# Attention inversions at later steps, and a depthwise convolution moved from TensorE to VectorE

## Chip, cores and metric

The kernel runs on one core of a Trainium2 chip. The metric is the device time of one execution in microseconds (us), as a median over runs.

## What is computed

Four images of 64x64 tokens with 128 channels go through one network. Of its parts the change touches two.

In the first layer `x` is split by channels in halves. The right half goes through a 1x1 convolution with silu and then into the selective scan block:

```python
xz = jnp.einsum('bhwd,ed->bhwe', x, in_proj_w)      # 64 -> 256 channels
xh, z = jnp.split(xz, 2, axis=-1)                   # 128 each
xh = lax.conv_general_dilated(xh, dw_w, ..., feature_group_count=D_INNER) + dw_b   # 3x3, depthwise
xh = _silu(xh)                                      # then scanned in four directions; z becomes the gate
```

The left half goes through a 1x1 convolution, two full 3x3 convolutions of 64 channels with relu (c1, c2) and a 1x1 convolution (c3). The second layer is causal attention with eight heads, each row of the weighted sums divided by its softmax sum, and then a mixture of eight experts, two per token.

## The kernel before

The stages follow each other and share no time: `prepare` (weights), `conv_front`, `state_scan`, `conv_back`, `attention`, `experts`. Within a stage each engine runs its own program, written out by hand, and semaphores order them. An engine takes its instructions strictly in program order.

**conv_front** (L209 to L404) loops over the four images. A chunk is 512 tokens (8 rows of the image), eight chunks to an image. TensorE first transposes x (L305), VectorE copies the result to `x_ch` (L386). Then comes the first phase, one input projection a chunk (`ps_in`, L310), its silu on ScalarE into the two halves of `act_in` (L348), and on VectorE the writes into the padded images `pad_l` (L392) and `pad_r` (L395), each held twice, shifted by a row, so that a matmul covers two taps of a 3x3 kernel. Six products (`product`, L295) then make up a 3x3 convolution.

The second phase has eleven rounds g. Round g does on TensorE the six products of the depthwise convolution of chunk g with its input projection folded in (`ps_xh`, taps worked out in `prepare` at L148), the gate (`ps_gate`, L319), the six products of c1 for chunk g interleaved with the six of c2 for chunk g-2, and c3 for chunk g-3 (L338). Each float32 matmul shows as two instructions (passes). ScalarE takes each result out: silu to `dirs[0]` (L355), silu to `gate_sb` (L359), relu of c1 in two copies (L362), relu of c2 (L369), relu of c3 (L375). Every result has one PSUM buffer, so the waits (L316 to L326) hold a product back until the result before it is out:

```python
pe.wait_ge(c1_relu, first + g)
...
if 2 <= g < CHUNKS + 2:
    pe.wait_ge(c2_relu, first + g - 2)
```

After the last `dirs[0]` VectorE makes the three other directions (L399 to L403), and then turns to the next image. SyncE's queue stores the gate (L263) and the left half (L273) chunk by chunk, the four directions of 2 MB each (L265, L269, L275), and loads x of the next image (L253) once this one is transposed.

**attention** (L1210 to L1600) goes through 8 units (an image and a half of the heads). A unit has 8 query blocks, block i with 4(i+1) steps, 144 steps in all; the blocks begin at steps `STEPS` = 0, 4, 12, 24, 40, 60, 84, 112. A step x computes scores (L1388), their exp on ScalarE (L1489), and the weighted sum (L1436); beside them TensorE computes scores for later blocks (L1375), whose maxima VectorE takes (L1542), two a step. Both kinds of scores and their masks (L1365) share a ring of three PSUM slots in a fixed order (`RING_ORDER`), so an engine that stops soon stops the others.

When block i is summed, ScalarE copies the sums out (`copy_out`, L1496, into one of two halves of `o_sb`) and SyncE's queue runs `divide` (L1302 to L1316): it stores the row of sums, loads it again spread over partitions (`sums`, L1307), waits for VectorE's reciprocal (`invert`, L1566), stores and broadcasts it (L1309, L1313), waits for GpSimd's product (L1535), stores the result (L1316), then loads q of the next unit for this block (L1289) and k and v for the next (L1280, L1283), moves maxima where they are due (L1295 to L1299), and only then begins the next `divide`. VectorE runs `invert` at these steps; the first entry is the last block of the unit before, and entry k+1 is block k:

```python
INVERT_STEPS = [STEPS[1] + 1, STEPS[2] - 1] + [STEPS[i] + 3 for i in range(2, QBLOCKS)]
# 5, 11, 15, 27, 43, 63, 87, 115
```

## Time and profile before

| | us |
|---|---|
| median of 3 runs | 8576.29 |
| lowest and highest of them | 8565.38, 8578.05 |
| the profiled execution, its own time | 8561.77 |
| its span | 8559.8 |
| conv_front in it (first load of x to the next stage's first load) | 22.95 to 600.89 |
| busy share of it | TensorE 80%, VectorE 83%, ScalarE 60%, GpSimd 43% |
| attention in it (first load to the last inversion) | 4876.44 to 8028.24 |

The span is the time from the first to the last instruction of the profiled execution; 2 us lie around it. PE is TensorE, PEld its weight loads, DVE VectorE, ACT ScalarE, POOL GpSimd and SPq SyncE's queue. PEclk is TensorE's granted clock, 1.00 being 2.4 GHz and 0.50 being 1.2 GHz. In a timeline row the bracket at the end is how long the engine was idle before the row and what ended it; rows of the same kind that follow closely are merged, with their number as x.

### The profile page before, as it was taken

What the parts mean: (1) busy time and instruction counts of PE and PEld (TensorE: products, weight loads), DVE (VectorE), ACT (ScalarE), POOL (GpSimd) and SP (SyncE); (2) the same over time, 40 slices, a digit from 0 to 9 for tenths busy, and PEclk for the clock granted to TensorE, in tenths of its full rate; (3) what the DMA queues carried; (4) which work ended last, traced back from release to release, by engine and by line L of the source; (5) the groups of instructions that cost most, each with busy time, mean ns of one, the idle gap of its engine ahead of it and who ended that gap; (6) DMA issues with size and microseconds to landing.
All of it is one profiled execution on the core that took longest, in us unless ns stands there. A gap on an engine that the chain in (4) does not pass through costs nothing. (4 is left out here: it accounts for less than half of the span.)

```text
span 8559.8 us, 130326 instructions
## 1 busy us (share of the span) xinstructions
PE 6821.7 (80%) x41552; PEld 2527.7 (30%) x41584; DVE 7067.2 (83%) x6838; ACT 5128.5 (60%) x7567; POOL 3680.2 (43%) x1881
## 2 busy tenths in 40 slices
PE   7977777777777777777755479899898999989777
PEld 2322222222222222222222222232232223222344
DVE  2119999999999999999945588888798888879688
ACT  2335555555555555555535358787787878778522
POOL 0018888888888888898810000000000000000266
PEclk9989999999999999999977679999999999999999
DMA  3234444444444444444455510101101010101122
GB/s 105 74 127 168 170 168 160 168 170 168 160 168 170 166 160 170 168 168 161 168 182 186 174 28 19 36 19 32 29 24 31 24 31 18 35 27 27 41 68 65
DMA packets 405156, 905.59 MB, mean 106 GB/s; under 512 B 71866, under 2 KB 173114, under 8 KB 404554
## 3 DMA queue, kind: packets, MB, share of 16 engines
q1 hardware_dynamic: 404828, 900.88, 31.7%
q8 instruction: 247, 4.05, 0.2%
q14 instruction: 81, 0.66, 0.0%
HBM read 747.68 MB, written 152.99 MB: 105 GB/s over the span
## 5 line engine op out<-in xcount | busy, mean ns | idle before, releaser
L1542 DVE TENSOR_REDUCE at_top<-at_ring 128x2 f32<-128x1024 f32 (+2 forms) x2384 | 2615.6, 1129 | 356.4 <-PE at_ring L1365 228.2
L1489 ACT ACTIVATE at_weights<-at_ring,d 128x1024 f32<-128x1024 f32 (+3 forms) x2304 | 2384.0, 1041 | 595.5 <-PE at_ring L1388 376.7
L733 POOL TENSOR_TENSOR ss_drive<-ss_b_sb,ss_dx 128x1024 f32<-128x1024 f32 x1028 | 2409.6, 2356 | 397.8 <-DVE ss_h L827 364.0
L827 DVE TENSOR_TENSOR_SCAN ss_h<-ss_ps_decay,ss_carry,ss_drive 128x1024 f32<-128x1024 f32 x1025 | 2403.3, 2345 | 64.8 <-POOL ss_drive L733 60.1
L654 ACT ACTIVATE ss_ps_decay<-ss_delta,d 128x512 f32 (+1 forms) x2053 | 1399.3, 682 | 1375.5 <-DVE ss_h L827 1375.5
L539 PE MATMUL ss_ps_y<-ss_hc,c 128*128 128x512 f32 x4104 | 1984.5, 604 | 137.4 <-POOL ss_bc L782 137.4
L1535 POOL TENSOR_TENSOR at_o_out<-at_o_sb,at_inverse 128x512 f32<-128x512 f32 x64 | 81.3, 1270 | 3644.0 <-DMA at_inverse<-shares 3644.0
L1436 PE MATMUL at_ps_o<-at_weights,at_v_sb 128*32 128x256 f32 (+2 forms) x16896 | 1384.0, 400 | 14.7 <-ACT at_weights L1489 13.9
L836 DVE TENSOR_TENSOR ss_hc<-ss_h,ss_ps_c 128x1024 f32<-128x1024 f32 x1025 | 1251.9, 1221 | 78.5 <-PE ss_ps_c L529 40.5
L529 PE MATMUL ss_ps_c<-ss_bc,c 96*128 (+1 forms) x2052 | 634.4, 391 | 782.3 <-DVE ss_hc L836 761.9
L1375 PE MATMUL at_ring<-at_k_sb,at_q_sb 48*128 48x512 f16 (+3 forms) x4768 | 912.9, 381 | 178.7 <-DVE at_top L1542 48.5
L539 PEld LDWEIGHTS ss_ps_y<-ss_hc,c 128*128 128x128 f32 x4104 | 785.3, 193 | 824.1 <-issue 572.6
L1388 PE MATMUL at_ring<-at_q_sb,at_k_sb 51*128 51x512 f16 (+3 forms) x4612 | 876.3, 377 | 118.0 <-DVE at_top L1542 111.8
L529 PEld LDWEIGHTS ss_ps_c<-ss_bc,c 96*128 96x128 bf16 x2052 | 136.5, 98 | 1604.5 <-DVE ss_hc L836 1451.9
L1388 PEld LDWEIGHTS at_ring<-at_q_sb,at_k_sb 51*128 51x128 f16 x4612 | 222.3, 93 | 1073.4 <-DVE at_top L1542 619.6
L1436 PEld LDWEIGHTS at_ps_o<-at_weights,at_v_sb 128*32 128x32 f32 x16896 | 336.8, 109 | 489.2 <-issue 405.2
L1375 PEld LDWEIGHTS at_ring<-at_k_sb,at_q_sb 48*128 48x128 f16 x4768 | 233.0, 94 | 603.3 <-ACT at_weights L1489 416.4
L399 DVE COPY cf_dir<-cf_dir 128x4096 f32<-128x4096 f32 x4 | 15.2, 3798 | 354.6 <-ACT cf_dir L355 354.6
L1701 PE MATMUL ex_ps_e<-w,ex_xn_ch 128*128 128x512 f32 x512 | 265.1, 599 | 53.7 <-DVE ex_product L1845 52.0
L1365 PE MATMUL at_ring<-c 64*128 64x128 bf16 x4232 | 298.2, 221 | 0.0
L784 POOL MEMSET ss_carry<- 128x32 f32 x1 | 0.1, 124 | 566.0 <-POOLq L210 566.0
L1756 POOL TENSOR_TENSOR ex_half<-ex_product 128x512 f32<-128x512 f32 x128 | 161.8, 1264 | 184.8 <-DVE ex_product L1845 184.8
(195 smaller groups left out, 6213.6 us busy)
## 6 DMA issues: line engine op xcount, KB each, us to landing
ss_b_sb<-b_rows SPq DMA_DIRECT2D x1032, 512.0 KB, 3.7
cb_y<-scan_out SPq DMA_DIRECT2D x20, 2048.0 KB, 10.6
ss_x_in<-scan_in SPq DMA_DIRECT2D x66, 512.0 KB, 5.8
scan_in<-cf_dir SPq DMA_DIRECT2D x16, 2048.0 KB, 6.9
scan_out<-ss_y_sb SPq DMA_DIRECT2D x64, 512.0 KB, 5.9
ex_att<-attended SPq DMA_DIRECT2D x68, 256.0 KB, 2.8
at_v_sb<-values SPq DMA_DIRECT2D x65, 256.0 KB, 2.8
values<-cb_v_sb SPq DMA_DIRECT2D x64, 256.0 KB, 2.2
```

What stands on the lines that cost most here:

```text
L529: last = nc.tensor.matmul(ps_c[:, i * BANK:(i + 1) * BANK], select[:, n * P:(n + 1) * P], bc[:, ds(half(q) + i * BANK, BANK)], start=True, ...
L539: nc.tensor.matmul(ps_y[:, bank(i)], ident, hc[:, n % 2, bank(i)], start=False, stop=(n == STATES - 1)).then_inc(summed, 1)
L654: nc.scalar.activation(ps_decay[:, at:at + BANK], delta[:, ds(half(q) + i * BANK, BANK)], ACT.Exp, scale=neg_a[:, ds(direction(q) * STATES ...
L733: nc.gpsimd.tensor_tensor(drive[:, n % RING, :], b_sb[:, n % RING, :], dx[:, ds(half(q), STEP)], ALU.mult).then_inc(driven, 1)
L827: nc.vector.tensor_tensor_scan(h[:, n % 2, :], decay_of(n), drive[:, n % RING, :], initial=carry[:, ds(((q % SCAN_CHUNKS + SCAN_CHUNKS - 1 ...
L836: nc.vector.tensor_tensor(hc[:, n % 2, :], h[:, n % 2, :], ps_c[:, :], ALU.mult).then_inc(multiplied, 1)
L1365: last = nc.tensor.matmul(outs[e], ident16[half][rows], mask[half][rows], start=False, stop=half == 1)
L1375: last = nc.tensor.matmul(outs[e], q_sb[rows, j, p, t * P:(t + 1) * P], k_sb[rows, r, p, kk * BANK:kk * BANK + width], start=True, stop=no ...
L1388: last = nc.tensor.matmul(outs[e], k_sb[rows, r, p, y * P:(y + 1) * P], q_sb[rows, i, p, off:BANK], start=True, stop=not diag)
L1436: last = nc.tensor.matmul(ps_o[h * SLOT:(h + 1) * SLOT, first:end], v_sb[:, r, y, h * SLOT:(h + 1) * SLOT], weights[:, x % 2, h // 2, h % ...
L1489: nc.scalar.activation(weights[:, x % 2, p, :, off:BANK], ring[place][:, :].rearrange("p (e q) -> p e q", q=BANK)[:, :, off:BANK], ACT.Exp ...
L1542: nc.vector.reduce_max(top[:, :, p, t, kk], ring[slot][:, :].rearrange("p (e q) -> p e q", q=BANK)[:, :, 0:width], AX.X).then_inc(maxed, 1)
```

## The change

In `attention` the first four inversions move: the steps become 7, 15, 23, 33, and from 43 on they stay. In `conv_front` the projection of the depthwise branch is one matmul a chunk, in the first phase, straight from `act_in`, as is the gate; ScalarE copies the projection into one padded image `pad_x`; VectorE does the nine taps as one multiplication and eight multiply-adds for each chunk, two chunks (a pair) at a time, into `mixed`, which holds two pairs; ScalarE takes the silu of a pair with one instruction of 1024 columns, after the relu of c2 in rounds 3, 5, 7 and 9. The stores of the directions move behind those of the left half. `prepare` works out no taps, the weights have 759 columns fewer, and its semaphores are cleared behind a barrier.

```diff
+TAPS = 9
...
-    ("xh", P), ("gate", P), ("dw", PRODUCTS * P), ("dw_b", 1),
+    ("xh", P), ("gate", P), ("dw", TAPS), ("dw_b", 1),
...
-    ("taps", PRODUCTS * P), ("dt", DIRS * P), ("neg_a", DIRS * STATES), ("cv_out", P),
+    ("dt", DIRS * P), ("neg_a", DIRS * STATES), ("cv_out", P),
...
-        sem = lambda name: ctx.enter_context(nc.semaphore(name))
+        sem = lambda name: nc.alloc_semaphore(name=name)
...
-
-            for t in range(PRODUCTS):
-                nc.vector.tensor_tensor(DERIVED.of(d, "taps")[:, t * P:(t + 1) * P], WEIGHTS.of(w, "xh"),
-                                        WEIGHTS.of(w, "dw")[:, t * P:(t + 1) * P], ALU.mult)
...
+    nc.clear_and_free_semaphores([loaded, products, exp_done, chain])
+    nc.all_engine_barrier()
...
-        pad_l, pad_r, pad2 = (sb(n, [P, PAD, PAD]) for n in ("pad_l", "pad_r", "pad2"))
+        pad_l, pad_x, pad2 = (sb(n, [P, PAD, PAD]) for n in ("pad_l", "pad_x", "pad2"))
...
+        mixed = sb("mixed", [P, 4, BANK])
...
                 sp.wait_ge(transposed, b * CHUNKS + CHUNKS)
                 load_x((b + 1) % IMAGES)
-                for g in range(CHUNKS + 3):
-                    if g < CHUNKS:
-                        sp.wait_ge(gate_silu, b * CHUNKS + g + 1)
-                        sp.dma_start(gate[b, :, g * BANK:(g + 1) * BANK], gate_sb[:, g % 2, :]).then_inc(gate_stored[g % 2], 16)
-                    if g == CHUNKS:
+                for g in range(CHUNKS):
+                    sp.wait_ge(gate_silu, b * CHUNKS + g + 1)
+                    sp.dma_start(gate[b, :, g * BANK:(g + 1) * BANK], gate_sb[:, g % 2, :]).then_inc(gate_stored[g % 2], 16)
+                for h in range(CHUNKS):
+                    sp.wait_ge(c3_relu, b * CHUNKS + h + 1)
+                    sp.dma_start(left[b, :, h * BANK:(h + 1) * BANK], left_sb[0:HALF, h % 2, :]).then_inc(left_stored[h % 2], 16)
+                    if h == CHUNKS - 2:
+                        sp.wait_ge(xh_silu, b * CHUNKS + CHUNKS)
                         sp.dma_start(scan_in[b, 0], dirs[0][:, :].rearrange("p (c t) -> p c t", t=STEP)).then_inc(dirs_stored, 16)
-                    if g > CHUNKS:
-                        k = g - CHUNKS
-                        sp.wait_ge(turned, b * (DIRS - 1) + k)
-                        sp.dma_start(scan_in[b, k], dirs[k][:, :].rearrange("p (c t) -> p c t", t=STEP)).then_inc(dirs_stored, 16)
-                    if g >= 3:
-                        h = g - 3
-                        sp.wait_ge(c3_relu, b * CHUNKS + h + 1)
-                        sp.dma_start(left[b, :, h * BANK:(h + 1) * BANK], left_sb[0:HALF, h % 2, :]).then_inc(left_stored[h % 2], 16)
-                sp.wait_ge(turned, b * (DIRS - 1) + 3)
-                sp.dma_start(scan_in[b, 3], dirs[3][:, :].rearrange("p (c t) -> p c t", t=STEP)).then_inc(dirs_stored, 16)
+                for k in range(1, DIRS):
+                    sp.wait_ge(turned, b * (DIRS - 1) + k)
+                    sp.dma_start(scan_in[b, k], dirs[k][:, :].rearrange("p (c t) -> p c t", t=STEP)).then_inc(dirs_stored, 16)
...
-                for g in range(CHUNKS):
-                    pe.wait_ge(x_copied, first + g + 1)
-                    pe.wait_ge(in_silu, first + g)
-                    nc.tensor.matmul(ps_in[:, :], in1x1, x_ch[:, g * BANK:(g + 1) * BANK], start=True, stop=True).then_inc(in_done, 1)
+                for g in range(CHUNKS + 1):
+                    if g < CHUNKS:
+                        pe.wait_ge(x_copied, first + g + 1)
+                        pe.wait_ge(in_silu, first + g)
+                        nc.tensor.matmul(ps_in[:, :], in1x1, x_ch[:, g * BANK:(g + 1) * BANK], start=True, stop=True).then_inc(in_done, 1)
+                    if g:
+                        h = g - 1
+                        pe.wait_ge(in_silu, first + h + 1)
+                        pe.wait_ge(xh_copied, first + h)
+                        nc.tensor.matmul(ps_xh[:, :], xh_w, act_in[:, h % 2, :], start=True, stop=True).then_inc(xh_done, 1)
+                        pe.wait_ge(gate_silu, first + h)
+                        nc.tensor.matmul(ps_gate[:, :], gate_w, act_in[:, h % 2, :], start=True, stop=True).then_inc(gate_done, 1)
                 for g in range(CHUNKS + 3):
                     if g < CHUNKS:
                         pe.wait_ge(padded, first + min(g + 2, CHUNKS))
-                        pe.wait_ge(xh_silu, first + g)
-                        for t in range(PRODUCTS):
-                            last = product(ps_xh[:, :], pad_r, g, taps, P, t)
-                        last.then_inc(xh_done, 1)
-                        pe.wait_ge(gate_silu, first + g)
-                        nc.tensor.matmul(ps_gate[:, :], gate_w, window(pad_r, g, 1, 1), start=True, stop=True).then_inc(gate_done, 1)
                         pe.wait_ge(c1_relu, first + g)
                     elif g - 2 < CHUNKS:
                         pe.wait_ge(c1_relu, first + CHUNKS)
...
                 first = b * CHUNKS
-                for g in range(CHUNKS):
-                    act.wait_ge(in_done, first + g + 1)
-                    act.wait_ge(padded, first + max(g - 1, 0))
-                    nc.scalar.activation(act_in[:, g % 2, :], ps_in[:, :], ACT.Silu, bias=WEIGHTS.of(w, "in_bias"),
-                                         scale=WEIGHTS.of(w, "in_scale")).then_inc(in_silu, 1)
-                act.wait_ge(dirs_stored, b * DIRS * 16)
+                act.wait_ge(tapped, b * (CHUNKS // 2) * PAIR_TAPS)
+                for g in range(CHUNKS + 1):
+                    if g < CHUNKS:
+                        act.wait_ge(in_done, first + g + 1)
+                        act.wait_ge(padded, first + max(g - 1, 0))
+                        act.wait_ge(gate_done, first + max(g - 1, 0))
+                        nc.scalar.activation(act_in[:, g % 2, :], ps_in[:, :], ACT.Silu, bias=WEIGHTS.of(w, "in_bias"),
+                                             scale=WEIGHTS.of(w, "in_scale")).then_inc(in_silu, 1)
+                    if g:
+                        h = g - 1
+                        act.wait_ge(xh_done, first + h + 1)
+                        nc.scalar.activation(inner(pad_x, h, ALL), rows_of(ps_xh[:, :]), ACT.Copy).then_inc(xh_copied, 1)
+                        act.wait_ge(gate_done, first + h + 1)
+                        act.wait_ge(gate_stored[h % 2], (b * (CHUNKS // 2) + h // 2) * 16)
+                        nc.scalar.activation(gate_sb[:, h % 2, :], ps_gate[:, :], ACT.Silu).then_inc(gate_silu, 1)
                 act.wait_ge(c2_done, first)
                 for g in range(CHUNKS + 3):
                     if g < CHUNKS:
-                        act.wait_ge(xh_done, first + g + 1)
-                        nc.scalar.activation(dirs[0][:, g * BANK:(g + 1) * BANK], ps_xh[:, :], ACT.Silu,
-                                             bias=WEIGHTS.of(w, "dw_b")).then_inc(xh_silu, 1)
-                        act.wait_ge(gate_done, first + g + 1)
-                        act.wait_ge(gate_stored[g % 2], (b * (CHUNKS // 2) + g // 2) * 16)
-                        nc.scalar.activation(gate_sb[:, g % 2, :], ps_gate[:, :], ACT.Silu).then_inc(gate_silu, 1)
                         act.wait_ge(c1_done, first + g + 1)
...
@@ -368,6 +371,12 @@
                         act.wait_ge(c3_done, first + max(h - 1, 0))
                         nc.scalar.activation(conv2[HIGH, h % 2, :], ps_c2[HIGH, :], ACT.Relu, bias=DERIVED.of(d, "c2_bias", start=HALF),
                                              scale=WEIGHTS.of(w, "bn2_g", start=HALF)).then_inc(c2_relu, 1)
+                        if h % 2:
+                            act.wait_ge(tapped, (b * (CHUNKS // 2) + h // 2 + 1) * PAIR_TAPS)
+                            if h == 1:
+                                act.wait_ge(dirs_stored, b * DIRS * 16)
+                            nc.scalar.activation(dirs[0][:, (h - 1) * BANK:(h + 1) * BANK], mixed[:, h // 2 % 2 * 2:h // 2 % 2 * 2 + 2, :], ACT.Silu,
+                                                 bias=WEIGHTS.of(w, "dw_b")).then_inc(xh_silu, 2)
                     if g >= 3:
...
+            taps = WEIGHTS.of(w, "dw")
+
+            def depthwise(b, g):
+
+                pair = b * (CHUNKS // 2) + g // 2
+                dve.wait_ge(xh_copied, b * CHUNKS + min(g + 3, CHUNKS))
+                dve.wait_ge(xh_silu, b * CHUNKS + max(g - 2, 0))
+                for t in range(TAPS):
+                    for i in range(2):
+                        out = rows_of(mixed[:, g // 2 % 2 * 2 + i, :])
+                        near = window(pad_x, g + i, t // 3, t % 3)
+                        if t == 0:
+                            nc.vector.tensor_scalar(out, near, taps[:, 0:1], None, ALU.mult).then_inc(tapped, 1)
+                        else:
+                            dve.wait_ge(tapped, pair * PAIR_TAPS + 2 * t + i - 1)
+                            nc.vector.scalar_tensor_tensor(out=out, in0=near, scalar=taps[:, t:t + 1], in1=out,
+                                                           op0=ALU.mult, op1=ALU.add).then_inc(tapped, 1)
+
             dve.wait_ge(cleared, 4)
             with dve.Fori(0, IMAGES) as b:
                 first = b * CHUNKS
@@ -385,17 +412,17 @@
                     dve.wait_ge(transposed, first + g + 1)
                     nc.vector.tensor_copy(x_ch[:, g * BANK:(g + 1) * BANK], ps_tr[g % 2][:, :]).then_inc(x_copied, 1)
                 dve.wait_ge(c1_done, first)
-                dve.wait_ge(gate_done, first)
                 for g in range(CHUNKS):
                     dve.wait_ge(in_silu, first + g + 1)
                     for part, higher in ((LOW, 0), (HIGH, 1)):
-                        nc.vector.tensor_scalar(inner(pad_l, g, part, higher), rows_of(act_in[LOW, g % 2, :]), WEIGHTS.of(w, "bn0_scale", HALF),
-                                                WEIGHTS.of(w, "bn0_bias", HALF), ALU.mult, ALU.add)
-                    for part, higher in ((LOW, 1), (HIGH, 0)):
-                        last = nc.vector.tensor_copy(inner(pad_r, g, part, higher), rows_of(act_in[HIGH, g % 2, :]))
+                        last = nc.vector.tensor_scalar(inner(pad_l, g, part, higher), rows_of(act_in[LOW, g % 2, :]), WEIGHTS.of(w, "bn0_scale", HALF),
+                                                       WEIGHTS.of(w, "bn0_bias", HALF), ALU.mult, ALU.add)
                     last.then_inc(padded, 1)
+                for g in range(0, CHUNKS, 2):
+                    depthwise(b, g)
 
                 dve.wait_ge(xh_silu, first + CHUNKS)
+                dve.wait_ge(dirs_stored, b * DIRS * 16)
                 nc.vector.tensor_copy(dirs[1][:, :].rearrange("p (s r) -> p s r", r=SIDE),
                                       dirs[0][:, :].rearrange("p (r s) -> p s r", s=SIDE)).then_inc(turned, 1)
                 nc.vector.tensor_copy(dirs[2][:, :], dirs[0][:, ::-1]).then_inc(turned, 1)
...
-INVERT_STEPS = [STEPS[1] + 1, STEPS[2] - 1] + [STEPS[i] + 3 for i in range(2, QBLOCKS)]
+INVERT_STEPS = [STEPS[1] + 3, STEPS[2] + 3, STEPS[3] - 1, STEPS[3] + 9] + [STEPS[i] + 3 for i in range(4, QBLOCKS)]
...
-    col("xh")[L], col("xh")[R], col("gate")[R] = g("in_proj_w")[:P].T, g("in_proj_w")[:P].T, g("in_proj_w")[P:].T
-    dw = g("dw_w").reshape(3, 3 * P)
-    col("dw")[R], col("dw")[L, :3 * P] = np.concatenate([dw[0], dw[2]]), dw[1]
+    col("xh")[R], col("gate")[R] = g("in_proj_w")[:P].T, g("in_proj_w")[P:].T
+    col("dw")[:] = g("dw_w").reshape(TAPS, P).T
```

## Rows read from the trace of the kernel before

**Rows 1.** Chain of waits: who waited, for whom, us, times, longest.

```profile
DVE at_share L1566 <- DMA at_sums<-shares: 76.9, 16, 7.0
```

**Rows 2.** Timeline of VectorE, attention: start, us, instruction, idle before.

```profile
5384.04 0.24 DVE L1566 RECIPROCAL at_share<-at_sums 128x16 f32<-128x16 f32 x1
...
5403.06 0.25 DVE L1566 RECIPROCAL at_share<-at_sums 128x16 f32<-128x16 f32 x1 [4.29 <-DMA at_sums<-shares]
...
5420.55 0.25 DVE L1566 RECIPROCAL at_share<-at_sums 128x16 f32<-128x16 f32 x1 [5.74 <-DMA at_sums<-shares]
```

**Rows 3.** Timeline of VectorE, the two inversions that follow.

```profile
5452.70 0.24 DVE L1566 RECIPROCAL at_share<-at_sums 128x16 f32<-128x16 f32 x1
...
5492.72 0.24 DVE L1566 RECIPROCAL at_share<-at_sums 128x16 f32<-128x16 f32 x1
```

**Rows 4.** Timeline of VectorE, the same two inversions in the last unit.

```profile
7659.04 0.24 DVE L1566 RECIPROCAL at_share<-at_sums 128x16 f32<-128x16 f32 x1
...
7727.89 0.24 DVE L1566 RECIPROCAL at_share<-at_sums 128x16 f32<-128x16 f32 x1
```

**Rows 5.** Windows of attention: us, engines busy, PEclk, DMA share, GB/s.

```profile
5404.00:5415.00 11.00, 10.47 (x89) 2.59 (x90) 9.90 (x9) 7.21 (x7) 1.27 (x1) 0.74 0.26 74
```

**Rows 6.** Timeline of SyncE's queue between two inversions.

```profile
5403.34 0.33 SPq L1309 DMA_DIRECT2D shares<-at_share  x1
...
5418.84 0.35 SPq L1307 DMA_DIRECT2D at_sums<-shares  x1
```

**Rows 7.** Timeline of TensorE, front convolution, steady part and its end.

```profile
73.96 5.42 PE L295 MATMUL cf_ps_xh<-cf_pad_r,d 128*128 128x512 f32 x12
...
80.16 5.37 PE L295 MATMUL cf_ps_c<-cf_pad_l,w 128*64 128x512 f32 x12
...
160.52 4.05 PE L295 MATMUL cf_ps_c<-cf_pad,w 128*64 128x512 f32 x9 [1.69 <-ACT cf_conv L369]
```

**Rows 8.** Timeline of ScalarE, front convolution.

```profile
74.06 1.56 ACT L362 ACTIVATE cf_pad<-cf_ps_c,d,w 64x512 f32<-64x512 f32 x2 [4.70 <-PE cf_ps_c L295]
...
158.01 1.56 ACT L362 ACTIVATE cf_pad<-cf_ps_c,d,w 64x512 f32<-64x512 f32 x2 [4.70 <-PE cf_ps_c L295]
...
172.18 0.77 ACT L369 ACTIVATE cf_conv<-cf_ps_c,d,w 64x512 f32<-64x512 f32 x1 [4.81 <-PE cf_ps_c L295]
```

**Rows 9.** Timeline of TensorE, second image, input projections and first convolution.

```profile
180.19 1.02 PE L310 MATMUL cf_ps_in<-cf_x_ch,w 128*128 128x512 f32 x2
...
193.04 2.05 PE L310 MATMUL cf_ps_in<-cf_x_ch,w 128*128 128x512 f32 x2 [0.96 <-ACT cf_act_in L348]
...
205.55 0.65 PE L295 MATMUL cf_ps_c<-cf_pad_l,w 128*64 128x512 f32 x1
```

**Rows 10.** Groups of VectorE instructions by line: busy us, mean ns.

```profile
L392 DVE TENSOR_SCALAR cf_pad_l<-cf_act_in,w 64x512 f32<-64x512 f32 x64 | 34.5, 539 | 19.9 <-ACT cf_act_in L348 18.6
...
L1141 DVE SCALAR_TENSOR_TENSOR cb_lo<-cb_ps_xr,d,cb_hi 128x512 f16<-128x512 f32 x16 | 12.0, 748 | 0.6
```

**Rows 11.** Timeline of VectorE at the end of the first image.

```profile
152.58 3.79 DVE L399 COPY cf_dir<-cf_dir 128x4096 f32<-128x4096 f32 x1 [88.91 <-ACT cf_dir L355]
...
158.49 2.28 DVE L403 COPY cf_dir<-cf_dir 128x4096 f32<-128x4096 f32 x1
175.47 1.29 DVE L386 COPY cf_x_ch<-cf_ps_tr 128x512 f32<-128x512 f32 x2 [14.70 <-PE cf_ps_tr L305]
```

**Rows 12.** Timeline of SyncE's queue: loads of x, end of the stage.

```profile
180.58 10.63 SPq L253 DMA_DIRECT2D cf_x_tok<-x_in  x8
...
589.45 1.17 SPq L275 DMA_DIRECT2D scan_in<-cf_dir  x1
600.89 0.37 SPq L469 DMA_DIRECT2D ss_x_in<-scan_in  x1
```

**Rows 13.** Windows around the end of the first image.

```profile
184.00:186.00 2.00, 1.10 (x2) 0.30 (x2) 1.92 (x5) 0.72 (x2) 0.00 (x0) 1.00 1.03 412
```

**Rows 14.** DMA issues by tensor: count, KB each, median us to landing.

```profile
gate_dram<-cf_gate_sb SPq DMA_DIRECT2D x32, 256.0 KB, 2.0
```

More of the change, by code:

```diff
@@ L229, in conv_front @@
         in_done, in_silu, padded = sem("in_done"), sem("in_silu"), sem("padded")
-        xh_done, xh_silu, gate_done, gate_silu = sem("xh_done"), sem("xh_silu"), sem("gate_done"), sem("gate_silu")
+        xh_done, xh_copied, tapped, xh_silu = sem("xh_done"), sem("xh_copied"), sem("tapped"), sem("xh_silu")
+        gate_done, gate_silu = sem("gate_done"), sem("gate_silu")
         c1_done, c1_relu, c2_done, c2_relu = sem("c1_done"), sem("c1_relu"), sem("c2_done"), sem("c2_relu")
@@ L235, in conv_front @@
         block = ctx.enter_context(nc.Block())
+        PAIR_TAPS = 2 * TAPS
         def window(pad, g, dy, dx):
@@ L242, in inner @@
             return pad[part, g * ROWS + 1 - higher:(g + 1) * ROWS + 1 - higher, 1:SIDE + 1]
-        LOW, HIGH = slice(0, HALF), slice(HALF, P)
+        LOW, HIGH, ALL = slice(0, HALF), slice(HALF, P), slice(0, P)
         def rows_of(tile):
@@ L283, in _ @@
         def _(pool):
-            for tile in (pad_l, pad_r, pad2, conv2):
+            for tile in (pad_l, pad_x, pad2, conv2):
                 nc.gpsimd.memset(tile[:, :, :], 0.0).then_inc(cleared, 1)
@@ L288, in _ @@
         def _(pe):
-            in1x1, gate_w, c3 = WEIGHTS.of(w, "in1x1"), WEIGHTS.of(w, "gate"), WEIGHTS.of(w, "c3")
-            taps, c1, c2 = DERIVED.of(d, "taps"), WEIGHTS.of(w, "c1"), WEIGHTS.of(w, "c2")
+            in1x1, xh_w, gate_w, c3 = (WEIGHTS.of(w, n) for n in ("in1x1", "xh", "gate", "c3"))
+            c1, c2 = WEIGHTS.of(w, "c1"), WEIGHTS.of(w, "c2")
             ident = CONSTANTS.of(c, "ident")
```

## The prediction

> **What bounds the kernel now.** I read the chain of waits first. Of VectorE in attention it shows one wait that is not for another engine: the reciprocals wait for the DMA of the sums, 16 times, 76.9 us in all, 7.0 at most [rows 1]. The timeline of VectorE shows where: of a unit's eight inversions those at steps 11 and 15 wait, here 4.29 and 5.74 us, and those at 5, 27 and 43 do not [rows 2, 3]. Undisturbed steps take 2.50 us (40.02 us for the 16 from 27 to 43 [rows 3]). The 22 steps from 5 to 27 would take 55.0 at that rate; they took 68.66 here and 68.85 in the last unit [rows 2 to 4], the first and the last of seven units with both waits. So a unit loses some 13.7 us, though VectorE idles for only 10.0: TensorE stands still too, since the ring of three slots is full, and comes back at a granted clock of 0.74 over the next 11 us, partly at 1.2 GHz [rows 5]. Then I read the front convolution, where VectorE is idle most of the time and TensorE is the bound: a round has twelve passes of `ps_xh` in 5.42 us and twelve steps of c1 or c2 in 5.37 [rows 7]; the seven rounds between the first and the last relu of c1 took 83.95 [rows 8].
>
> **Attention, term by term.** After an inversion SyncE's queue stores the share, broadcasts, waits for the product, stores, loads q, k and v, and only then begins the next block's sums: from 5403.34 to the load of the sums at 5418.84 [rows 6]. The whole loop from one inversion to the next sums took 19.02 and 17.49 us here [rows 2]. Old distances of 6 and 4 steps are 15.0 and 10.0 us, so the wait was certain. The new ones are 8, 8, 10 and 10 steps, or 20.0, 20.0, 25.0 and 25.0. The first two pass by 1 to 2.5 us; in the third the queue also moves one set of maxima, 2 us more by the spacing of its own DMAs, which leaves 5. What is issued later by these steps: the share's store, four broadcasts, the result's store, q, k and v of a later unit, each by 5 to 20 us. Their users stand more than a block away. ScalarE's copy of block 2 at step 24 needs block 0 scaled, which is inverted at 15: 9 steps are 22 us for a few us of DMA. What is late next is therefore nothing on VectorE, and the step rate of 2.50 holds. Sum: 7 times 13.6, and one wait with its clock in the first unit, about 6: **-101 us**. Lower end of the gain: only the waits themselves, 76.9 less at most 7.0 for the one behind the last step, which stays: -70. Upper end -105.
>
> **Front convolution, second phase.** `ps_xh` and the gate leave the round, so nothing covers the relus. That state is visible in the old tail, where only c2 and c3 run: TensorE idles 1.69 us before the next c2 at 160.52, after the relu of c1 that began at 158.01 [rows 7, 8]. The new round is c2 and c1 5.37, relu of c1 1.56, relu of c2 0.77 [rows 8], and 0.2 between: 7.9 us, with c3 inside; the first two rounds have no c2 and take 7.1. The seven rounds become 2 x 7.1 + 5 x 7.9 = 53.7 instead of 83.95: **-30 us an image, -121 in all**. The new silu of 1024 columns stands behind both relus, so it delays no round.
>
> **VectorE's taps.** Eighteen instructions a pair. The nearest rows are 0.54 us (a scaled write into a padded tile) and 0.75 (a multiply-add that reads PSUM) [rows 10]. I take 0.75 for the sixteen, since the form is the same: 13.1 us a pair, 52 an image, beside TensorE. Each waits for the second instruction before it, done by then. Due are pair 0 at 30 us after the first c1, pair 2 (which may begin at 31) at 62, pair 3 at 74. VectorE has 54 instructions before 62, so they reach the path only above 1.1 us each, beyond both rows. Cost 0. The old half-writes of `pad_r` go, also off the path.
>
> **First phase and the turn of an image.** I count from R, the end of the last relu of c2 (172.95 in the first image [rows 8]). Before, c1 began at R + 32.6 [rows 9].
> - The last silu now ends at R + 1.2, then come the three copies, 8.2 us from 152.58 to 160.77, which used to lie beside the last rounds; the next image's first copy moves from R + 2.5 to R + 9.6 [rows 11]. TensorE idles there, so I add 1 us for transposes at 1.2 GHz. First input projection: from R + 7.2 [rows 9] to R + 15.3.
> - The loop now has three products a chunk. A product is two passes, a sixth of 5.16: 0.86. Three with gaps are 2.95 us, eight chunks and the last pair of products 25.4; and 2.5 for a start at half clock, as a projection took 2.05 instead of 1.02 [rows 9]. That makes R + 43.2.
> - The third gate needs the first gate's store. SyncE's queue is then still issuing the loads of x, 10.63 us from the last transpose on [rows 12], and in the DMA engines 8.4 MB of directions, now stored in one burst from R + 3.7, take 20.4 us at 412 GB/s [rows 13], and x (2.1 MB) 5 or more behind them: with 2.0 us of its own [rows 14] the store lands at R + 31 to R + 35, I take 33, and the third gate could go at R + 28. A stall of 5, and 1 for the clock. c1 begins at **R + 49**, +16 us for each of three turns, **+48**. In the first image only one load of x is in the way and the old half-clock stretch goes: 0.
> - At the end of the stage the last store went out at 589.45 and the scan began at 600.89 [rows 12]; now 8.4 MB drain until R + 24 instead of R + 15: **+10**.
> - `prepare` loses six small products and 0.4 MB of weights, and gains a barrier: -2.
>
> A statement of the Trainium skill bears on the stall (DMA: Bandwidth & Descriptors, "Queues, rings and completion order"): on each engine the descriptors of one queue are consumed in ring order. By it the gate's store waits for everything in front; without it the store would land 2 us after its issue at about R + 26, the stall would be nil, and the sum 18 us lower. The 2.0 us of [rows 14] was measured with nothing in front, so the trace does not decide.
>
> **Sum.** -101 - 121 + 48 + 10 - 2 = -166 against the profiled execution's 8561.8: 8396. The median of the runs shown is 14.5 higher, so for a median I say **8410**.
>
> **Rivals.**
> 1. *The waits come back at the new steps.* The spacing of 20.0 us is only 1 above the longer of the two loops shown [rows 2]; if the queue's loop grows with the transfers to 22, two waits of 2 us a unit with their clock loss stay, 16 x 3 = 48 us: 8458. Against it: at 27 and 43, with more room, none waits. Chance 0.10.
> 2. *The first phase eats the front's gain.* If TensorE stays at half clock through the whole phase, as it did when it was busy 1.02 and idle 0.96 us a chunk [rows 9], eight chunks cost 2.57 more each, of which some 5 lie in the stall and the start is counted: 15 more an image, 60 in all, 8470. Against it: it is busy 2.6 of 2.95 us now. Chance 0.12.
> 3. *Slower: the second phase runs at 1.2 GHz.* The new rounds leave TensorE idle for 1.7 of 7.9 us. Should the clock fall for that, each of ten rounds takes 5.1 us more and the eleventh 1: 52 an image, 208 in all, and 8410 becomes 8618. It turns slower than before once over four fifths of the rounds are at half clock. The row at 160.52 speaks against it: the same 1.69 us of idle time, and nine passes in 4.05 us after it, the old pace [rows 7]. Chance 0.04. The Trainium skill (TensorE: Matmul & The Clock Gate, "A second HAM failure mode") tells of a kernel that idles a little between groups of matmuls, at each change of PSUM bank, and whose clock swings; by that rule this rival would come true, and the row at 160.52 does not agree with it.
> 4. *The change does less than it says:* TensorE and VectorE in attention are bound together elsewhere, so that the stall's end only moves it. Then only the front's 65 us remain: 8511. The clean 2.50 us of [rows 3] speaks against it. Chance 0.02.
>
> The forecast itself has 0.72.
>
> **Range and chances.** About 0.2% (17 us) is what a measurement here can tell from no change. Low end: attention -105 and no stall of the gate's store and no half clock, 27 better than counted: 8410 - 31 = 8379. High end: rivals 1 and 2, taken one at a time with the lower attention gain, 8442 to 8480. Range 8378 to 8478. Faster 0.95, same 0.01, slower 0.04.
>
> **What would show it.** In the changed trace: no reciprocal with a DMA wait except the last; 65 us for the 26 steps from a unit's first inversion (7) to its fourth (33); from one relu of c1 to the next 7.9 us in the steady rounds; VectorE at 13 us a pair with the silus never waiting; a third gate that waits for a DMA; some 7 us of idle TensorE between images; the front 65 us shorter in all. The prediction is wrong if a DMA wait is left at steps 15 or 23, if the multiply-adds take over 1.1 us, if PEclk is under 0.9 in the second phase, or if the front is over 20 us off 65.

## The result, and the profile after

| | before | after |
|---|---|---|
| median of four runs, us | 8577.15 | 8417.29 |
| lowest and highest | 8565.38, 8578.05 | 8414.14, 8425.21 |
| the profiled execution, its own time and its span | 8561.77, 8559.8 | 8416.33, 8414.4 |

The ratio is 0.9818, 95% interval 0.9801 to 0.9835. The forecast was 8410, range 8378 to 8478. Between the two spans lie 145.4 us, and marks in each trace split them. The first load of the scan comes 69.9 us earlier (600.89 [rows 12], 530.98 after), which is the front with `prepare`. From attention's first load to its last inversion it is 78.7 us less. The stages between them took 3.3 us more, a difference of the size that shows between traces of one and the same stage: in the run with the new steps alone, whose front is the old one, the first load of the scan came at 603.94, 3.0 later.

**Attention.** The inversions of a unit in the changed trace, at steps 7, 15, 23 and 33 (timeline of VectorE; the inversion at step 7 divides the last block of the unit before), first in the second unit, then in the third:

```profile
5315.56 0.24 DVE L1593 RECIPROCAL at_share<-at_sums 128x16 f32<-128x16 f32 x1
5338.02 0.24 DVE L1593 RECIPROCAL at_share<-at_sums 128x16 f32<-128x16 f32 x1
5358.31 0.23 DVE L1593 RECIPROCAL at_share<-at_sums 128x16 f32<-128x16 f32 x1
5383.69 0.24 DVE L1593 RECIPROCAL at_share<-at_sums 128x16 f32<-128x16 f32 x1
...
5684.52 0.24 DVE L1593 RECIPROCAL at_share<-at_sums 128x16 f32<-128x16 f32 x1
5704.88 0.24 DVE L1593 RECIPROCAL at_share<-at_sums 128x16 f32<-128x16 f32 x1
5725.12 0.23 DVE L1593 RECIPROCAL at_share<-at_sums 128x16 f32<-128x16 f32 x1
5752.84 0.24 DVE L1593 RECIPROCAL at_share<-at_sums 128x16 f32<-128x16 f32 x1
```

No row has a bracket: nothing waits any more where [rows 2] waited 4.29 and 5.74 us. But the 26 steps take 68.13 and 68.32 us, not the 65 forecast. In the second unit 2.5 of the surplus lies between steps 7 and 15 (22.46 for 20.0), in the third 2.7 between 23 and 33 (27.72 for 25.0). The windows of the first such stretch (columns as in [rows 5]):

```profile
5323.00:5326.00 3.00, 2.13 (x18) 0.56 (x18) 3.00 (x4) 2.46 (x3) 0.46 (x1) 1.00 0.33 113
5326.00:5329.00 3.00, 2.80 (x18) 0.64 (x22) 1.84 (x3) 1.75 (x3) 0.00 (x0) 0.50 0.27 73
5329.00:5332.00 3.00, 3.00 (x22) 0.49 (x14) 2.25 (x3) 1.63 (x2) 0.00 (x0) 0.50 0.46 123
```

TensorE is at 1.2 GHz for six microseconds, and nobody has waited for a DMA. The same place in the timelines of TensorE, first of the kernel before, then of the changed one:

```profile
5398.83 0.39 PE L1388 MATMUL at_ring<-at_q_sb,at_k_sb 51*128 51x512 f16 x2 [0.27 <-DVE at_top L1542]
5399.66 0.61 PE L1375 MATMUL at_ring<-at_k_sb,at_q_sb 48*128 48x512 f16 x2 [0.44 <-ACT at_weights L1489]
5400.20 1.08 PE L1436 MATMUL at_ps_o<-at_weights,at_v_sb 128*32 128x256 f32 x8
5404.45 0.61 PE L1388 MATMUL at_ring<-at_q_sb,at_k_sb 51*128 51x512 f16 x2 [3.17 <-DVE at_top L1542]
```

```profile
5325.37 0.39 PE L1415 MATMUL at_ring<-at_q_sb,at_k_sb 51*128 51x512 f16 x2 [0.27 <-DVE at_top L1569]
5326.20 0.61 PE L1402 MATMUL at_ring<-at_k_sb,at_q_sb 48*128 48x512 f16 x2 [0.44 <-ACT at_weights L1516]
5326.74 1.08 PE L1463 MATMUL at_ps_o<-at_weights,at_v_sb 128*32 128x256 f32 x8
5327.75 0.61 PE L1415 MATMUL at_ring<-at_q_sb,at_k_sb 51*128 51x512 f16 x2
```

The rows are the same up to the fourth. In both kernels the clock falls to 1.2 GHz at the second row (0.61 us, where rows of this kind take 0.39 at 2.4 GHz), and in the old one that is *before* TensorE stood still for 3.17 us. So the half clock of [rows 5] began ahead of TensorE's stop, and not as its result. The second wait of the same unit is different. Windows of the kernel before, and the TensorE row that ends the stop:

```profile
5416.00:5419.00 3.00, 0.61 (x10) 0.12 (x8) 0.00 (x0) 0.86 (x1) 0.00 (x0) 1.00 0.40 117
5419.00:5422.00 3.00, 0.86 (x8) 0.43 (x8) 1.12 (x3) 0.21 (x1) 0.00 (x0) 0.67 0.06 6
```

```profile
5421.14 0.61 PE L1388 MATMUL at_ring<-at_q_sb,at_k_sb 51*128 51x512 f16 x2 [4.53 <-DVE at_top L1542]
```

Here the clock was at 2.4 GHz when TensorE stopped and fell during the stop. Over the seven units with both waits, the clock records of the old trace show the fall ahead of the stop at the first wait in five units and during it in two; at the second wait it came during the stop or within 0.8 us of its end in all seven, and in the changed trace that second fall is missing. From the inversion at step 115 of the first unit to the last one, TensorE ran at 1.2 GHz in 28 stretches, 174 us in all, before, and in 15 stretches, 89 us, after. So half of the half clock did go with the waits. The time won there is 71.9 us, against 66.2 us of waits that went: the 85 us of half clock cost little beyond the waits beside which they lay.

**Front, second phase.** Timeline of ScalarE in the first image, steady rounds, and of TensorE at the start of one:

```profile
98.07 1.56 ACT L365 ACTIVATE cf_pad<-cf_ps_c,d,w 64x512 f32<-64x512 f32 x2 [3.64 <-PE cf_ps_c L293]
99.66 0.77 ACT L372 ACTIVATE cf_conv<-cf_ps_c,d,w 64x512 f32<-64x512 f32 x1
...
105.95 1.56 ACT L365 ACTIVATE cf_pad<-cf_ps_c,d,w 64x512 f32<-64x512 f32 x2 [4.81 <-PE cf_ps_c L293]
```

```profile
100.58 0.61 PE L293 MATMUL cf_ps_c<-cf_pad_l,w 128*64 128x512 f32 x1 [1.69 <-ACT cf_conv L372]
```

A round is 7.88 us, and TensorE waits the predicted 1.69 for the relu of c2. In each of the three later images one distance from relu to relu, the third of seven, took 9.57: here with the windows in it.

```profile
203.45 1.56 ACT L365 ACTIVATE cf_pad<-cf_ps_c,d,w 64x512 f32<-64x512 f32 x2 [5.47 <-PE cf_ps_c L293]
...
213.02 1.56 ACT L365 ACTIVATE cf_pad<-cf_ps_c,d,w 64x512 f32<-64x512 f32 x2 [7.21 <-PE cf_ps_c L293]
```

```profile
206.00:209.00 3.00, 3.00 (x8) 1.11 (x10) 0.00 (x0) 0.00 (x0) 0.00 (x0) 0.50 0.00 0
209.00:212.00 3.00, 3.00 (x16) 1.05 (x14) 0.00 (x0) 0.00 (x0) 0.00 (x0) 0.93 0.00 0
```

**VectorE's taps.** Timeline of VectorE:

```profile
72.57 0.88 DVE L401 TENSOR_SCALAR cf_mixed<-cf_pad_x,w 128x512 f32<-128x512 f32 x2
73.36 10.69 DVE L404 SCALAR_TENSOR_TENSOR cf_mixed<-cf_pad_x,w,cf_mixed 128x512 f32<-128x512 f32 x16
93.83 0.88 DVE L401 TENSOR_SCALAR cf_mixed<-cf_pad_x,w 128x512 f32<-128x512 f32 x2 [9.78 <-ACT cf_dir L378]
```

Sixteen multiply-adds take 10.69 us, 0.67 each; a pair takes 11.4. VectorE then waits 9.78 for a silu to free its buffer; the silu never waits for VectorE.

**Turn of the image.** R is 136.65, the end of the last relu of c2. Timelines of VectorE, SyncE's queue, ScalarE and TensorE:

```profile
137.95 3.71 DVE L426 COPY cf_dir<-cf_dir 128x4096 f32<-128x4096 f32 x1 [16.88 <-ACT cf_dir L378]
...
145.98 1.28 DVE L413 COPY cf_x_ch<-cf_ps_tr 128x512 f32<-128x512 f32 x2
```

```profile
152.27 12.98 SPq L255 DMA_DIRECT2D cf_x_tok<-x_in  x8
165.50 19.58 SPq L264 DMA_DIRECT2D gate_dram<-cf_gate_sb  x8
```

```profile
170.53 0.60 ACT L359 ACTIVATE cf_gate_sb<-cf_ps_gate 128x512 f32<-128x512 f32 x1 [8.94 <-DMA gate_dram<-cf_gate_sb]
```

```profile
151.87 1.02 PE L309 MATMUL cf_ps_in<-cf_x_ch,w 128*128 128x512 f32 x2
...
171.18 2.08 PE L316 MATMUL cf_ps_gate<-cf_act_in,w 128*128 128x512 f32 x2 [7.65 <-ACT cf_gate_sb L359]
173.05 1.91 PE L309 MATMUL cf_ps_in<-cf_x_ch,w 128*128 128x512 f32 x2
...
183.87 5.36 PE L293 MATMUL cf_ps_c<-cf_pad_l,w 128*64 128x512 f32 x12
```

The first copy of x is at R + 9.3, the first input projection at R + 15.2. The gate's first store is ready before the loads of x are all issued, but it stands behind them in SyncE's queue and is issued only at 165.50, R + 28.9. It lands 5.0 us later, 0.7 after the last load of x, where a store of the gate with nothing in front takes 2.0 [rows 14]. So the third gate waits until R + 33.9. The first c1 is at R + 47.2. Four lines of the chain of waits sum it up:

```profile
DVE cf_dir L426 <- ACT cf_dir L378: 67.5, 4, 16.9
...
PE cf_ps_c L293 <- ACT cf_conv L372: 47.5, 28, 2.5
...
ACT cf_gate_sb L359 <- DMA gate_dram<-cf_gate_sb: 27.9, 4, 9.0
...
DVE at_share L1593 <- DMA at_sums<-shares: 5.6, 1, 5.6
```

### The profile page after: what moved, and what is told of

Same layout as the page of the kernel before. It is cut to its first block and busy times, and to the rows that moved or that the text cites. A ratio compares the mean times of both kernels' runs of the same rounds, so it can differ in the third digit from the quotient of the medians.

```text
span 8414.4 us, 130281 instructions
## 1 busy us (share of the span) xinstructions
PE 6646.5 (79%) x41264; PEld 2477.4 (29%) x41264; DVE 7218.1 (86%) x7056; ACT 5143.0 (61%) x7583; POOL 3680.1 (44%) x1881
## 5 line engine op out<-in xcount | busy, mean ns | idle before, releaser
L1392 PEld LDWEIGHTS at_ring<-c 64*128 64x128 bf16 x4232 | 202.7, 97 | 61.5 <-issue 4.7
## 6 DMA issues: line engine op xcount, KB each, us to landing
cb_y<-scan_out SPq DMA_DIRECT2D x20, 2048.0 KB, 10.8
```

The lines of the kernel that those rows point to most:

```text
L1392: last = nc.tensor.matmul(outs[e], ident16[half][rows], mask[half][rows], start=False, stop=half == 1)
```

## The experiments

Times are medians of four runs; the ratio is to the kernel before on the same chip.

### Each part alone

The kernel before with only the new steps, and the changed kernel with the old ones:

```diff
-INVERT_STEPS = [STEPS[1] + 1, STEPS[2] - 1] + [STEPS[i] + 3 for i in range(2, QBLOCKS)]
+INVERT_STEPS = [STEPS[1] + 3, STEPS[2] + 3, STEPS[3] - 1, STEPS[3] + 9] + [STEPS[i] + 3 for i in range(4, QBLOCKS)]
```

> The kernel before with the new inversion steps alone. Theory (the two parts add, each stage on its own): conv_front stays at 578 us, and attention loses what the changed kernel's trace shows, 10.5 us a unit (379.2 to 368.6 between inversions of the last block), 75 us in all: 8502 as a median, ratio 0.991. No reciprocal waits for a DMA except the last; one stretch at half clock a unit stays. Rival (my own term of the sum, 13.6 us a unit): 8476, ratio 0.988.

Measured 8490.06, ratio 0.9901 [0.9884, 0.9917].

> The changed kernel with the old inversion steps. Theory: the front alone is worth the shift of the scan's first load, 600.89 to 530.98, 70 us: 8507, ratio 0.992; the 16 waits for the sums are back with 77 us. Rival: the front's gain needs the other part or is partly given back later (other tile addresses, other DMA times): ratio nearer 0.995.

Measured 8504.65, ratio 0.9918 [0.9901, 0.9935]. The product of the two ratios is 0.9820, that of the whole change 0.9818: the parts add up, and neither needs the other. The expectations count from 8577; on this chip the kernel before had a median of 8569.52, so the steps alone bring 79.5 us, between the 75 of the theory and the 101 of the prediction and near the first, and the front alone brings 64.9 where its theory had 70.

### One of the two waits back

```diff
-INVERT_STEPS = [STEPS[1] + 3, STEPS[2] + 3, STEPS[3] - 1, STEPS[3] + 9] + ...
+INVERT_STEPS = [STEPS[1] + 1, STEPS[2] - 1, STEPS[3] - 1, STEPS[3] + 9] + ...
```

> The changed kernel with steps 5, 11, 23, 33 in place of 7, 15, 23, 33: one wait a unit is put back, the one at step 11, in seven units (the first has none there). Theory A, from the changed kernel's trace: TensorE falls to half clock at the end of block 1 with or without the wait, so the wait costs only its own idle time, some 4.5 us, in 7 units 31 us: 8448. Theory B, the prediction's term: a wait costs its idle time and the half clock after it, 6.8 us, in 7 units 48 us: 8465.

Measured 8449.12, ratio 0.9858 [0.9842, 0.9874]. Its chain of waits:

```profile
DVE at_share L1593 <- DMA at_sums<-shares: 31.9, 8, 5.5
```

That is 26.3 us of waiting more than in the changed kernel. Another run of the same chip, whose time is that of the changed kernel (8419.23, below), is 29.9 faster. The theory without the clock (A, 8448) came true, the one with it (B, 8465) did not. So a microsecond of wait costs 1.1; and between the front alone and that run it is 71.6 us of waits (77.2 less 5.6) for 85.4, or 1.2. The medians scatter by some 5 us, so 1.1 and 1.2 are one number. The prediction's terms were 1.4: 101 us for 70 of waits. The half clock came back too, 41 us of it (130 us in the stretch where the changed kernel has 89), and yet the time is that of the waits.

### More work for VectorE

Each multiply-add of a chunk (both chunks of a pair, or one of them) is followed by another of the same shape into `x_ch`, which nobody reads then; the result does not change.

```diff
                             nc.vector.scalar_tensor_tensor(out=out, in0=near, scalar=taps[:, t:t + 1], in1=out,
                                                            op0=ALU.mult, op1=ALU.add).then_inc(tapped, 1)
+                        if i:    # or: if True
+                            nc.vector.scalar_tensor_tensor(out=rows_of(x_ch[...]), in0=near, scalar=taps[:, t:t + 1],
+                                                           in1=near, op0=ALU.mult, op1=ALU.add)
```

> The changed kernel with nine more multiply-adds a pair on VectorE, into the free x_ch. A pair takes 11.4 + 9 x 0.66 = 17.3 us, so the pairs end at 16, 33, 50 and 68 us after the first c1, and the silus come at 30, 46, 61 and 74. Theory (the taps lie beside TensorE until a pair takes over about 20 us): same time as the changed kernel, 8417 within 10. Rival (VectorE's work is on the path): 4 x 4 x 5.9 = 94 us more, 8511.

Measured 8419.23, ratio 0.9823 [0.9807, 0.984]. A pair now begins 17.36 us after the last (78.73 after 61.37), 0.96 for each of the eighteen, and costs nothing.

> The changed kernel with eighteen more multiply-adds a pair. A pair takes 23.3 us, the pairs end at 22, 45, 68 and 92 us after the first c1; the silus of pairs 2 and 3 come late by 7 and 18. Theory (threshold near 20 us a pair): 18 us an image more, 71 in all, 8488. Rival (all of it on the path): 4 x 4 x 11.9 = 190, 8607. Rival (never on the path): 8417.

Measured 8481.52, ratio 0.9892 [0.9875, 0.9908]. That is 64 us over the changed kernel, near the 71 of the theory. A pair takes 23.32 us, 1.30 for each of the eighteen, and now the silus wait:

```profile
ACT cf_dir L378 <- DVE cf_mixed L404: 78.7, 8, 14.4
```

The threshold worked out beforehand, 1.1 us or 19.8 a pair, lies between the two.

### The stall of the third gate

The loads of x issued behind the stores of the gate:

```diff
-                sp.wait_ge(transposed, b * CHUNKS + CHUNKS)
-                load_x((b + 1) % IMAGES)
                 for g in range(CHUNKS):
                     sp.wait_ge(gate_silu, b * CHUNKS + g + 1)
                     sp.dma_start(gate[b, ...], gate_sb[:, g % 2, :]).then_inc(gate_stored[g % 2], 16)
+                sp.wait_ge(transposed, b * CHUNKS + CHUNKS)
+                load_x((b + 1) % IMAGES)
```

> The changed kernel with the loads of the next x issued after the eight gate stores. Theory (the third gate waits for the first gate's store, which stands behind 2.1 MB of x in the queue): the gate's wait of 8.94 us a turn falls to 1 or 2, set by the directions' burst, and the first phase takes 22 us instead of 32: 3 x 10 + 1 = 31 us less, 8386. Rival (the directions' 8.4 MB alone hold it): the wait falls only by the x data's share of issue, 3 us a turn, 8408.

Measured 8388.99, ratio 0.9786 [0.9769, 0.9802], near the theory's 8386. The wait for the gate's store is now 3.4 us in three times, where it was 27.9 in four, and the first load of the scan is at 500.14, 30.8 earlier.

### The silus and the directions earlier

The silus of the pairs at chunks 0, 1, 3 and 4 of c2 instead of 1, 3, 5 and 7, and the directions stored among the last outputs of c3, so that VectorE's three copies and 8 MB of stores lie beside the last rounds of TensorE:

```diff
+        PAIR_AT = (0, 1, 3, 4)
+        STORED_AT = {3: (0,), 4: (1, 2), 5: (3,)}
...
-                        if h % 2:
-                            act.wait_ge(tapped, (b * (CHUNKS // 2) + h // 2 + 1) * PAIR_TAPS)
+                        if h in PAIR_AT:
+                            q = PAIR_AT.index(h)
+                            act.wait_ge(tapped, (b * (CHUNKS // 2) + q + 1) * PAIR_TAPS)
```

> The changed kernel with the four silus of pairs in rounds 2, 3, 5 and 6 instead of 3, 5, 7, 9, and the directions stored with the left stores of chunks 3, 4 and 5. Theory (the turn of an image stands in VectorE's copies behind the last silu, and the burst of directions behind them): the copies end before the last relu, 7 us a turn less, 10 less at the end of the stage, and the gate's wait of 8.9 falls to about 3, 8 less a turn with its clock: 21 + 10 + 24 = 55, 8362. Rival (the taps are not ready so early and ScalarE waits for them in front of c1's relu): no gain or a loss.

Measured 8348.7, ratio 0.9736 [0.9719, 0.9752], 13 us under the 8362 expected: both the turn (from one last relu of c2 to the next 105.1 us, which were 122.8) and the end of the stage (8.5 us after the last relu's start, which were 26.6) became shorter. The order on SyncE's queue is that of the changed kernel, x ahead of the gates, and yet:

```profile
144.18 5.50 SPq L257 DMA_DIRECT2D cf_x_tok<-x_in  x8
149.92 12.79 SPq L266 DMA_DIRECT2D gate_dram<-cf_gate_sb  x6
```

The eight loads take 5.50 us to issue, where they took 12.98 in the changed kernel, with two of the four directions still on their way, and 10.63 before [rows 12]. The gate's wait is down to 4.4 us in four.

> Both of the last two edits. Theory: what is left of the gate's wait goes too, 55 + 9 = 64 us less than the changed kernel, 8353. If the two edits took the same wait away, the sum is no better than the earlier silus alone, 8362.

Measured 8344.14, ratio 0.9733 [0.9716, 0.9749], no wait for the gate's store left, and no gain over the run above that its scatter of some 10 us would let one see. Moving x saved 28 us alone and 5 or nothing here: both edits take away the same wait.

### Two PSUM banks for each result

The last kernel once more; now c1 alternates between `ps_c1` and the idle `ps_xh`, c2 between `ps_c2` and `ps_gate`, and c2 starts a round later (the fourth silu moves to chunk 5, and the stores of the directions by two chunks):

```diff
+        ps_c1s, ps_c2s = (ps_c1, ps_xh), (ps_c2, ps_gate)
...
-                for g in range(CHUNKS + 3):
+                for g in range(CHUNKS + 4):
-                        pe.wait_ge(c1_relu, first + g)
+                        pe.wait_ge(c1_relu, first + max(g - 1, 0))
...
-                            last1 = product(ps_c1[LOW, :], pad_l, g, c1, HALF, t)
+                            last1 = product(ps_c1s[g % 2][LOW, :], pad_l, g, c1, HALF, t)
```

> The changed kernel with the early silu and the x loads behind the gates (as in the run before), and in the second phase the results of c1 and of c2 in two PSUM banks each, so that the first product of a round no longer waits until ScalarE has read the last round's result; c2 starts one round later (12 rounds for 11). Theory: the 1.7 us for which TensorE stands in each round are a hand-over in one buffer, so steady rounds fall from 7.88 us to about 6.1 and the first ones from 7.05 to about 5.2; from the first c1 to the last relu 74 us become 64, 10 us an image, 40 us in all: 8304 us. Rival 1: ScalarE's and VectorE's own work in a round is the bound (a round stays at 7.5 or more, and the round added costs 7 us an image): 8370 us. Rival 2: with the products denser TensorE falls to half clock in the second phase more than now: rounds near 10 us and above 8400 us.

Measured 8299.05, ratio 0.9683 [0.9667, 0.9699]. Its timeline of ScalarE:

```profile
88.14 1.56 ACT L371 ACTIVATE cf_pad<-cf_ps_c,d,w 64x512 f32<-64x512 f32 x2 [1.61 <-PE cf_ps_c L295]
...
94.15 1.56 ACT L371 ACTIVATE cf_pad<-cf_ps_xh,d,w 64x512 f32<-64x512 f32 x2 [1.76 <-PE cf_ps_xh L295]
```

It came out 5 us under the theory's 8304. A round is 6.01 us, the work of TensorE alone (the products of c1 and c2, and c3; TensorE is busy in all of the window from 85 to 100 us), and the line of TensorE waiting for the relu of c2 at the head of a round is gone from the chain of waits. The scan's first load is at 413.55, 42.5 earlier than in the run before it. This version is the best of those run: 269 us under the kernel before, 118 under the changed one. It leaves something at the edges: the scan's first load is 20.5 us after the last relu's start, where it was 8.5 in the run before it, and the third gate waits 3.0 us again at each turn.

## Why the prediction was right, and where it was not

| term | forecast | measured | from |
|---|---|---|---|
| attention, seven units | -95 (13.6 each) | -71.9 (10.3 each) | from the inversion at step 115 of the first unit to the last of all: 2728.8, 2656.9 |
| attention, first unit | -6 | -6.8 | from the first load to the same inversion |
| second phase, four images | -121 | -116.7 | first to last relu of c1: 83.95 [rows 8], now 53.5 once, 55.2 three times |
| first image, the rest | 0 | -4.5 | first relu of c1 at 68.21, was 74.06, less `prepare` |
| three turns | +48 | +44.0 | first c1 at R + 47.2, was 32.6 |
| a slow stretch of the old fourth image | none | -2.3 | its period was 139.2, the others' 136.9 |
| end of the stage | +10 | +10.8 | 26.6 after the last relu's start, was 15.7 |
| `prepare` | -2 | -1.4 | first load of x at 21.57, was 22.95 |
| scan and back | 0 | +3.3 | |
| sum | -166 | -145.5 | |

**The mechanism held in both parts**, and no rival came true as a whole. The step that failed is "TensorE stands still too, [...] and comes back at a granted clock of 0.74". The term of 13.6 us a unit was mis-sized: it counted 3.7 us beyond the waits as theirs, and measured 10.3, of which the waits are 9.5. Of the 13.7 us that [rows 2 to 4] lost against 2.50 a step, 3.1 to 3.3 are lost with no wait at all (68.13 and 68.32 for 65.0). The clock does fall at the waits, and half of its falls went with them; what was wrong is their price. The run with one wait back puts a wait at 1.1 us for each of its own, not 1.4. A stretch at 1.2 GHz that lies in no wait costs 2.1 to 2.3 us (22.46 beside 20.36 from step 7 to 15; 27.72 beside 25.38 from 23 to 33), and such stretches the changed kernel still has. The clean 2.50 of [rows 3] was taken from steps 27 to 43 of a unit in which the clock does not fall there, and carried to steps where it does. The lower end, -70, rested on the waits alone, and the measured -78.7 lies near it.

**The front came out at -69.9 against -65**, with these sizes:
- Rounds: 7.05 and 7.88 for 7.1 and 7.9. The relus stand uncovered as the old tail had shown.
- Taps: 0.67 us for the 0.75 taken; hidden, with a margin that the two runs of added work bound at 0.96 and 1.30.
- First phase: 2.57 us for three products instead of 2.95, and no start at half clock, so without the stall the phase would have ended earlier than the R + 43.2 counted. In exchange the gate's store cost 8.9 us of stall instead of 5, since the third gate was ready at about R + 25 and not R + 28. Its landing, R + 33.9 for 33, was right, and so was the sum of the two (R + 47.2 for 49). The two terms that meet in this wait erred in opposite directions.
- The stall hangs on the order in the queue. The prediction's reading without ring order, no stall at all, had the store issued at about R + 26 and the third gate ready at R + 28. It was issued at R + 28.9, because issuing the loads took 12.98 us and not 10.63, and the gate was ready at R + 25, so even a landing 2 us after the issue would have left a stall of some 6. With x behind it the longest wait is 1.2 us. The Trainium skill (DMA: Bandwidth & Descriptors, "Queues, rings and completion order") has a queue's descriptors consumed in ring order; the trace agrees: the store landed 5.0 us after its issue and 0.7 after the last load of x, and with x behind it 5.0 after its issue and 0.9 after the last direction, where with nothing in front it takes 2.0. Of the 8.94 us, 3.9 pass before the store is issued, 2.0 are its own, and 3.0 are the transfers in front. An emptier queue takes away most of the wait as well: the run with early silus keeps x ahead, and waits 1.3 at most.

**Rival 1** (the waits return) did not occur: one wait is left, the one behind the last step, 5.6. **Rival 2** (first phase at half clock) came only in the two products after the stall, 2.08 and 1.91 for 1.02. **Rival 3** (second phase at 1.2 GHz) came true in one round of eleven in three images, 1.7 us each, 5.1 in all instead of 208. So the rule of the Trainium skill (TensorE: Matmul & The Clock Gate, "A second HAM failure mode") describes something that this kernel can do: the trace agrees in three rounds (PEclk 0.50 from 206 to 209) and disagrees in the others, which have the same idle time of 1.7 us and PEclk 1.00. The same second phase has this slow round in all four images in the run of the front alone and in that with one wait back, and in one image in that with both edits to the turn. The run with two banks, whose TensorE does not idle in a round, has none. **Rival 4** (the stall only moves) fell with the steps alone, which brought 79.5 us.

**The total is nearer than its terms.** The sum said 8396 for the profiled execution, which took 8416.3: 20 off. The median was put 14.5 above it, since it stood so before; after, the median stands 1.0 above its profiled execution, so 8410 missed 8417 by 7 only. That nearness is luck. The upper end was also added up wrongly: rival 2 with the lower attention gain is 8410 + 60 + 31 = 8501, not 8480; it played no part here. What is left open: why the clock falls near step 11 in one unit and at step 23 in the next, and why once more later in each unit. No run was made to settle that.

## What to carry to other kernels

Before a stall is charged with the slow clock around it, look at the last passes *ahead* of it, and put one stall back alone to price it: here the slow stretches went with the waits, and the gain was the length of the waits and little more. A clean pace is to be read from the same steps as those it is carried to. When work leaves an engine that bounds a loop, its next bound is often a hand-over in a single buffer that the removed work used to cover, and the buffers that the work left idle can pay for the second one, as the last run shows (7.88 to 6.01 us a round).

## What the hardware showed that was not expected

- Issuing eight loads of x on SyncE at a turn takes 5.1 to 5.8 us in the runs where the directions have landed by then. It took 10.63 in the kernel before, where the last direction landed 8.1 us after the first load's issue, and 12.98 in the changed one, where it landed 10.5 after. What is still on its way ahead held up the issuing itself, not only the data.
- TensorE's granted clock halves in attention of the changed kernel about twice a unit (15 stretches in seven units), in the rows shown with no idle time over 0.44 us ahead of it, and in the front it mostly holds 2.4 GHz with 1.69 us idle in each round of 7.88. The idle time just ahead foretold neither.
- A multiply-add on VectorE whose first input is a window of a padded image, 128x512 in float32 from SBUF, takes 0.67 us in a row of sixteen; the one that reads PSUM and writes float16 took 0.75 [rows 10].
